# Attention and FFN on eight cores: the first two query tiles taken in two parts of the keys, and the VO matrix loaded ahead of the FFN weights

**Profile.** How to read it: one execution, slowest core, us unless ns; L and a number is a source line. 1 busy time by engine, 2 the same in 40 slices (tenths; PEclk the granted TensorE clock), 3 DMA queues, 4 the chain that set the end, 5 groups by cost and what they waited for, 6 DMA issues and landing times.

```text
span 465.5 us, 7070 instructions; the slowest of 8 cores (462.2 to 465.5 us)
## 1 busy us (share of the span) xinstructions
PE 410.6 (88%) x1994; PEld 189.7 (41%) x1994; DVE 280.6 (60%) x667; ACT 154.4 (33%) x279; POOL 63.0 (14%) x60
## 2 busy tenths in 40 slices
PE   0277775876979999999999999999999999999985
PEld 0244442332434444444444444444444444444432
DVE  2778953851575656666566657574847574723564
ACT  0378884161664140404040404040404041300110
POOL 5566770185000000000000000000000000000000
PEclk9998899797989999999999999999999999999998
DMA  8999992997538293947465564637382829385123
GB/s 203 320 337 330 302 291 53 185 165 122 101 24 159 55 171 68 161 79 148 86 141 105 122 120 107 129 99 130 99 136 92 149 81 134 101 198 97 23 68 136
DMA packets 112565, 65.47 MB, mean 141 GB/s; under 512 B 102032, under 2 KB 102032, under 8 KB 112528
## 3 DMA queue, kind: packets, MB, share of 16 engines
q1 hardware_dynamic: 111344, 62.67, 59.3%
q0 software_dynamic: 1184, 2.36, 3.5%
HBM read 34.08 MB, written 8.39 MB: 91 GB/s over the span
## 4 chain that ended last, share of the span: by engine, by line
PE 79%; DMA 6%; issue 5%; ACT 5%; DVE 4%; SPq 0%; DVEq 0%; ACTq 0%
PE pb L574 46%; PE pb L599 12%; PE pb L619 10%; PE pb L566 5%; PE pb L556 3%; DMA PT<-P 3%; DMA W<-xb 3%; ACT PT L455 2%; PE pb L547 2%; PE pb L630 1%; ACT lnv L445 1%; ACT xkT L460 1%; DVE S L289 1%; DVE mv L276 0%; SPq L154 0%
## 5 line engine op out<-in xcount | busy, mean ns | idle before, releaser
L574 PE MATMUL pb<-xn,PT 128*128 128x512 bf16 x1024 | 261.4, 384 | 11.0 <-DMA PT<-P 11.0
L574 PEld LDWEIGHTS pb<-xn,PT 128*128 128x128 bf16 x1024 | 100.7, 99 | 135.8 <-issue 17.8
L289 DVE TENSOR_SCALAR_CACHE_REDUCE S<-pb 128x512 f32<-128x512 f32 x128 | 87.9, 691 | 101.8 <-PE pb L566 100.1
L491 ACT CAST O<-pb 128x512 bf16<-128x512 f32 x32 | 18.7, 585 | 215.9 <-PE pb L574 215.9
L484 ACT ACTIVATE P<-S,nm 128x1024 bf16<-128x1024 f32 x64 | 72.7, 1136 | 24.9 <-DVE nm L294 24.9
L599 PE MATMUL pb<-VOc,OT 128*128 128x512 bf16 x256 | 75.6, 381 | 0.0
L566 PE MATMUL pb<-xkT,xqT 66*128 66x512 bf16 x128 | 49.0, 386 | 6.0 <-DVE S L289 2.8
L547 PE MATMUL pb<-ident,xn 128*128 128x128 bf16 x256 | 22.3, 244 | 29.4 <-POOL xn L244 16.8
L270 DVE BATCH_NORM_STATS2 st<-W 128x6 f32<-128x512 f32 x52 | 33.8, 664 | 9.8 <-DMA W<-xb 9.4
L599 PEld LDWEIGHTS pb<-VOc,OT 128*128 128x128 bf16 x256 | 25.3, 99 | 31.0 <-issue 1.1
L619 PE MATMUL pb<-wq,aqT 128*128 128x512 bf16 x128 | 35.8, 379 | 0.0
(11 more groups left out here) (61 smaller groups left out, 230.2 us busy)
## 6 DMA issues: line engine op xcount, KB each, us to landing
W<-xb SPq DMA_DIRECT2D x36, 512.0 KB, 7.2
hx<-xb SPq DMA_DIRECT2D x12, 512.0 KB, 6.4
y<-W SPq DMA_DIRECT2D x9, 512.0 KB, 7.1
W<-wt SPq DMA_DIRECT2D x8, 512.0 KB, 5.8
y<-hx SPq DMA_DIRECT2D x6, 512.0 KB, 6.0
VOc<-vo POOLq DMA_DIRECT2D x1, 2048.0 KB, 19.5
PT<-P SPq DMA_TRANSPOSE x64, 3.3
OT<-O SPq DMA_TRANSPOSE x32, 3.1
```

The lines of the kernel that those rows point to most:

```text
L289: e.tensor_scalar(out=S[:, 512 * j:512 * j + 512], in0=pb[s_bank(s)][:], scalar1=1.0, scalar2=None, op0=OP.mult, op1=OP.max, accum_out=pma ...
L574: last = e.matmul(pb[h][:], PT[t % 2][:, 128 * kb:128 * kb + 128], xn[:, 1024 * kb + 512 * h:1024 * kb + 512 * h + 512], start=(kb == 0), ...
```

**Old kernel.**

- three runs: 467.04, 471.76, 490.32 us
- median: 471.76 us
- the profiled execution, its own time: 467.09 us
- its span on the slowest core (all cores 462.2 to 465.5): 465.5 us
- busy: TensorE, VectorE, ScalarE, GpSimd: 88%, 60%, 33%, 14%
- mean granted TensorE clock on that core: 0.967
- TensorE idle, by what ended it: GpSimd's xn at the start; ScalarE's PT copies; DMA transposes PT<-P: 16.8; 12.4; 11.0 us

**Reference program.**

```
x  : 4 batches x 4096 tokens x 1024; Q, K: 64 x 1024; VO, weight: 1024 x 1024
n  = layernorm(x)
x  = x + softmax((n Q^T)(n K^T)^T / sqrt(1024)) @ (n VO)
n2 = layernorm(x)
w_scale = mean(|weight|) + 1e-8;  w = clip(round(weight / w_scale), -1, 1)
a_scale = max(|n2|, per row) + 1e-8;  a = round(clip(n2 / a_scale * 127, -128, 127))
out = x + (a @ w^T) * w_scale * a_scale / 127
```

**Change tried.**

- Query tiles 0 and 1 are taken in two parts, A (keys 0 to 2047) and B (keys 2048 to 4095). Part A is exponentiated with the maximum of its own scores. ScalarE evicts its product, times alpha = exp(max of A - max of all), to OA in float32; VectorE adds it to part B's product (`combine`) and writes O. Row sums are combined with the same alpha.
- The first 16 of the 32 products of part A of tile 0 stand behind the transposes of the last four token tiles, four behind each; after the loop the phases are A0 (its rest), A1, B0, B1, then tiles 2 to 15 as before. Part A's transposed exponentials lie in wq, which the FFN weights use later.
- Token tile 31 is normalised on VectorE instead of GpSimd, and the transposes of tiles 29 and 31 are evicted by VectorE instead of ScalarE.
- VO is loaded by GpSimd's queue ahead of the normalising of tile 28; three weight tiles are loaded behind the transposes of tile 0, five behind those of tile 1.
- The VO products of tiles 0 and 1 and the weight sums move back, and each FFN tile stands one query tile later; in the tail four FFN tiles (11 to 14) instead of three stand ahead of the last one. Scores use two PSUM banks throughout. The score operands have 64 rows instead of 66.

```diff
-S_LAG = 7
-S_STEP = {min(4 * j + 7, NT): j for j in range(NG - 1)}
...
-PAIRS = []
-for t in range(1, NQ):
-    PAIRS.append(("V", t - 1, 2))
-    if 0 <= t - 2 <= FF_LAST:
-        PAIRS.append(("F", t - 2, 4))
-PAIRS += [("F", 12, 4), ("V", 15, 2), ("F", 13, 6), ("F", 14, 4), ("F", 15, 2)]
+NE = 2
+S_LOOP = {7: (0, 0), 11: (0, 1), 15: (0, 2), 19: (0, 3), 23: (0, 4), 27: (0, 5), 30: (1, 0), 31: (1, 1)}
+S_LAG = 5
+S_AFTER = [(0, 6), (1, 2), (1, 3), (0, 7)]
+S_AT = {("A", 0, 6): (1, 4), ("A", 0, 7): (1, 5), ("A", 1, 0): (1, 6), ("A", 1, 1): (1, 7)}
+S_AT.update({("A", 1, 2 + p): (2, p) for p in range(4)})
+S_AT.update({("A", 1, 7): (2, 4), ("B", 0, 0): (2, 5), ("B", 0, 1): (2, 6), ("B", 0, 2): (2, 7)})
+S_AT.update({("B", 1, 1 + 2 * p): (3, p) for p in range(4)})
+S_AT.update({("", 2, p): (3, 4 + p) for p in range(4)})
+S_AT.update({("", 2, 7 + p): (4, p) for p in range(8)})
+S_AT.update({("", 3, 4 + p): (5, p) for p in range(8)})
+S_AT.update({("", t, 1 + p): (t + 2, p) for t in range(4, NQ - 2) for p in range(8)})
+PHASES = [("A", 0), ("A", 1), ("B", 0), ("B", 1)] + [("", t) for t in range(2, NQ)]
+S_ORDER = [S_LOOP[i] for i in sorted(S_LOOP)] + S_AFTER
+S_ORDER += [S_AT[(k, t, p)] for k, t in PHASES for p in range(16) if (k, t, p) in S_AT]
+S_POS = {u: n for n, u in enumerate(S_ORDER)}
+V_AT = {("B", 1, 2 + c): (0, c) for c in range(6)}
+V_AT.update({("", 2, c - 6): (0, c) for c in (6, 7)})
+V_AT.update({("", 2, 5 + c): (1, c) for c in range(DC)})
+V_AT.update({("", t, 2 + c): (t - 1, c) for t in range(3, NQ) for c in range(DC)})
+FF_LAST = NQ - 6
+F_AT = {("", t + 3, 8 + j): (t, j) for t in range(FF_LAST + 1) for j in range(DC)}
+WTOT_AT = ("", 2, 3)
+PAIRS = [("V", t, 2 if t else 4) for t in range(NQ - 1)] + [("F", t, 4) for t in range(FF_LAST + 1)]
+PAIRS += [("F", 11, 4), ("V", 15, 2), ("F", 12, 6), ("F", 13, 4), ("F", 14, 0), ("F", 15, 2)]
...
+        OA = [wq[:, 5120:7168].bitcast(F32), wq[:, 1024:3072].bitcast(F32)]
+        PTA = [wq[:, 1024 + 2048 * t:1024 + 2048 * (t + 1)] for t in range(NE)]
...
+        EXPS = [(0, 0), (0, 1), (1, 0), (1, 1), (0, 2), (0, 3), (1, 2), (1, 3)]
+        EXPS += [(t, q) for t in range(NE, NQ) for q in range(4)]
+        EXP_POS = {u: n for n, u in enumerate(EXPS)}
...
-            for q in range(4):
-                turn_p(0, q)
+            turn_p(0, 0)
+            turn_p(0, 1)
+            turn_p(1, 0)
+            turn_p(1, 1)
+            turn_p(0, 2)
+            turn_p(0, 3)
+            for j in (2, 3, 4):
+                weight(j)
+            turn_p(1, 2)
+            turn_p(1, 3)
+            for j in (5, 6, 7, 0, 1):
+                weight(j)
             load(0)
             load(1)
             turn_o(0, 0)
-            for q in range(4):
-                turn_p(1, q)
-            for t in range(1, NQ):
+            turn_p(2, 0)
+            turn_p(2, 1)
+            turn_o(0, 1)
+            turn_p(2, 2)
+            turn_p(2, 3)
+            turn_o(1, 0)
+            for t in range(2, NQ):
                 turn_o(t - 1, 1)
-                if t >= 2:
+                if t >= 4:
                     turn(t - 2)
                 if t + 1 < NQ:
                     for q in range(4):
                         turn_p(t + 1, q)
-                if t >= 2:
-                    load(t)
-                if 0 <= t - 3 <= FF_LAST:
-                    store(t - 3)
+                load(t)
+                if t == 3:
+                    turn(0)
+                    turn(1)
+                if 0 <= t - 4 <= FF_LAST:
+                    store(t - 4)
                 turn_o(t, 0)
             turn_o(NQ - 1, 1)
             turn(NQ - 2)
+            store(11)
...
-            for i in range(NT):
+            for i in range(NT - 1):
+                if i == NT - 4:
+                    e.wait_ge(d_x[(NT - 1) % NX], 16 * ((NT - 1) // NX + 1))
+                    e.dma_start(out=VOc[:].rearrange("p (c f) -> p c f", f=1024),
+                                in_=vo.rearrange("(c p) f -> p c f", p=128)).then_inc(d_vo, 16)
                 e.wait_ge(d_x[i % NX], 16 * (i // NX + 1))
                 e.wait_ge(v_nmr, i // 2 + 1)
                 e.tensor_scalar(out=xn[:, 1024 * i:1024 * (i + 1)], in0=xs[i % NX], scalar1=rstd[:, i:i + 1],
                                 scalar2=nmr[:, i:i + 1], op0=OP.mult, op1=OP.add).then_inc(g_xn, 1)
-            e.wait_ge(d_P[3], 16)
-            e.dma_start(out=VOc[:].rearrange("p (c f) -> p c f", f=1024),
-                        in_=vo.rearrange("(c p) f -> p c f", p=128)).then_inc(d_vo, 16)
...
             aggregate(NT - 1, both)
             shift(NT // 2 - 1)
...
+            normalise_last()
+            keep_scores(0, 5)
+            evict_xT(NT - 3)
+            keep_scores(1, 0)
+            evict_xT(NT - 1)
+            keep_scores(1, 1)
+            keep_scores(0, 6)
+            keep_scores(1, 2)
+            keep_scores(1, 3)
+            negmax_part(1)
+            keep_scores(0, 7)
             negmax(0)
+            for j in range(4, NG):
+                keep_scores(1, j)
+            negmax(1)
+            for j in range(NG):
+                keep_scores(2, j)
+            negmax(2)
+            def combine(t, h):
+                e.wait_ge(t_pv, 2 * t + h + 1)
+                e.wait_ge(a_oa, 2 * t + h + 1)
+                if t:
+                    e.wait_ge(d_O[h], 16 * t)
+                e.tensor_tensor(out=O[:, 512 * h:512 * h + 512], in0=pb[o_bank("B", t, h)][:],
+                                in1=OA[t][:, 512 * h:512 * h + 512], op=OP.add).then_inc(v_o, 1)
...
-            for j in (2, 3, 4, 5, 6, 7, 0, 1):
-                weight_abs(j)
+            combine(0, 0)
+            weight_abs(2)
+            weight_abs(3)
+            combine(0, 1)
+            weight_abs(4)
+            keep_scores(3, 0)
...
+            keep_scores(3, 4)
+            weight_abs(1)
+            for j in range(5, NG):
+                keep_scores(3, j)
+            negmax(3)
             settle()
             e.reduce_sum(out=wst[:, 0:1], in_=asum8[:], axis=AX).then_inc(v_wsum, 1)
-            for j in range(4):
-                keep_scores(1, j)
             weight_scale()
-            for j in range(4, NG):
-                keep_scores(1, j)
-            negmax(1)
-            for j in range(NG):
-                keep_scores(2, j)
-            negmax(2)
-            for t in range(1, NQ):
-                if 0 <= t - 3 <= FF_LAST:
-                    out_rows(t - 3)
+            row_inv(0)
+            chain(0)
+            for t in range(2, NQ):
+                if 0 <= t - 4 <= FF_LAST:
+                    out_rows(t - 4)
...
+                if i in (24, 26):
+                    exps(0, (i - 24) // 2)
                 if i >= 7 and i % 4 == 3:
                     evict_kq(i // 4 - 1)
             evict_xT(NT - 2)
-            evict_xT(NT - 1)
+            exps(1, 0)
+            exps(1, 1)
...
+            def factor(t):
+                e.wait_ge(v_nm, t + 1)
+                e.activation(out=alpha[:, t:t + 1], in_=nma[:, t:t + 1], func=AF.Exp, scale=-1.0,
+                             bias=nm[:, t:t + 1]).then_inc(a_alpha, 1)
+            def evict_first(t):
+                e.wait_ge(a_alpha, t + 1)
+                for h in range(2):
+                    e.wait_ge(t_pva, 2 * t + h + 1)
+                    e.activation(out=OA[t][:, 512 * h:512 * h + 512], in_=pb[o_bank("A", t, h)][:], func=AF.Copy,
+                                 scale=alpha[:, t:t + 1]).then_inc(a_oa, 1)
+            factor(0)
+            exps(0, 2)
+            exps(0, 3)
+            evict_first(0)
+            factor(1)
+            exps(1, 2)
+            exps(1, 3)
+            evict_first(1)
             for q in range(4):
-                exps(0, q)
-            evict_o(0, 0)
+                exps(2, q)
             for q in range(4):
-                exps(1, q)
-            evict_o(0, 1)
+                exps(3, q)
+            rstd2(0)
             for j in range(3):
                 weight_quant(j)
-            for q in range(4):
-                exps(2, q)
-            evict_o(1, 0)
+            evict_o(2, 0)
...
...
+            def pv(kind, t, pos):
+                half = 8 if kind == "" else 4
+                h = pos // half
+                first = 4 * (pos % half) + (16 if kind == "B" else 0)
+                stationary = PTA[t] if kind == "A" else PT[t % 2]
+                for kb in range(first, first + 4):
+                    if h == 0 and kb % 8 == 0:
+                        q = kb // 8
+                        if kind == "A":
+                            e.wait_ge(d_PA[t][q], 16)
+                        else:
+                            e.wait_ge(d_P[q], 16 * (t + 1) if q >= 2 else 16 * (t + 1 - NE))
+                    if kb == 0 and t > NE:
+                        e.wait_ge(a_o, 2 * (t - 1 - NE) + h + 1)
+                    elif kb == 0 and t == NE:
+                        e.wait_ge(a_oa, 3 + h)
```

(176 more changed lines are left out.)

141 lines of the change are left out of this document (73 added, 68 removed).

**Estimate beforehand.** TensorE, gapless from about 140 to 430 us, could gain only in waits, slow stretches and the tail: 22.0 us, less 4 for tile 0's O transpose and 2 for VectorE waits, net 16; 467.1 - 16 = 451 us, range 445 to 462.

**Outcome.** New time over old: 1.086, so slower.

The changed kernel takes 510.44 us (median of four runs, 507.07 to 510.67). Beside it the kernel before took 470.61 us. The ratio is 1.086, with a 95% interval of 1.077 to 1.095. The forecast was 451 us, with 445 to 462 as its range, so the time lies far outside it and on the other side. Executions in a slow state of the chip (490.32 us of the kernel before, and one of 537.54 us in a later experiment) are left out of the ratios but stand in the medians. The profiled execution has a span of 508.8 us on its slowest core, against 465.5 us.

A forecast was written before the change was run, and what follows sets the result against it.

The forecast's parts named there:

- does the same matmuls, so only its waits and its slow stretches there, and the tail, can give time: From about 140 to 430 us TensorE has no gap; only waits, slow stretches and the tail were counted as possible gains.
- Entry: Up to tile 0's other attention products: they start at 79.8 us instead of 83.5, with 16 products already done; gain 7.3 us.
- the forecast's own formula: Entry gain: old start minus new start of the other products, plus 3.6 us for 16 early products; 83.5 - 79.8 + 3.6 = 7.3 us.
- VO has landed: At tile 1's second parts: VO is loaded by then and 64 first-part products stand ahead, so the 6.44 us transpose wait goes.
- Tile 1's wait of 6.4 us and its slow restart: At tile 1: the 6.44 us transpose wait and some 1.9 us of eight slow products go; gain 8.3 us.
- The score waits: At 136 us: the 2.44 us wait and about 1.7 us slow restart go, as tile 0's VectorE chain comes later; gain 4.1 us.
- The O transpose of tile 0: Tile 0's O transpose, issued behind eight weight and two input loads: a loss of 4 us.
- The tail: At the end: a third FFN tile covers the wait for the last quantised tile; gain 2.3 us.
- The slow alternative named at 478 us: 10 us wait at the first FFN product, 12 us waits around tiles 0 to 2, entry gain only 3.6 us; slower: chance 0.05.

**Why the forecast was wrong.**

The change makes the kernel slower by 8.6%. **The main cause is a side edit: the score operands lost two of their 66 rows.** That edit alone, in the kernel before, took the time from 468.0 to 490.8 us; undone in the changed kernel, it took the time from 510.4 to 489.3 us. By the ratios to the kernel before, times 468 us, the loss of 40 us parts as follows, in the order in which the parts were undone: 20.0 us for the rows (1.086 to 1.043), 9.3 us for VO's load ahead of the first transposes (1.043 to 1.023), 4.8 us net for tile 0's O transpose behind 3.5 MB of loads (1.023 to 1.013), and 6 us that stay when all three are put right.

1. That TensorE "does the same matmuls, so only its waits and its slow stretches there, and the tail, can give time" from 140 us on. This is the step that failed. The matmuls are as many, 1994, but 128 of them have another shape. With 66 rows the weights of a score are loaded 0.21 us ahead of its matmul, under the one before. With 64 rows the load starts together with its own matmul, after 0.42 us in which the load path does nothing, and the load that follows is held in the same way. Each score then costs 0.20 us more (period 1.72 against 1.52 us) although the matmul itself is as long as before (0.39 against 0.38 us). TensorE stays "busy" all this time, so no wait of a matmul shows it; the row to look at is the weight load's, 125 waits for "issue" instead of 14. The forecast's sum had no term for it and gave no reason for that, though the shape stood in the diff. The Trainium skill, page "TensorEngine Tiling (Array Packing)", section "Tiling Modes", says that 64 rows are a tile mode of their own and that "Changing tiling mode (not just tile) drains the TensorE". The trace agrees with a drain at each side of a 64-row product, at 0.10 us each: the next matmul starts 0.32 us behind the score instead of 0.22, and the other half of the 0.20 us lies ahead of it. That 64 rows select this mode and 66 do not is what the two sizes run here suggest; no other size was run.

2. Entry, forecast as a gain of 7.3 us. The early products are done, but they and the rest came late: the last key projection ended at 89.4 us where I had put 74.3, and the other products began at 95.3 us where I had put 79.8. By the forecast's own formula that is 83.5 - 95.3 + 3.6 = a loss of 8.2 us. The first reason is VO. Its 2 MB were on their way from 63 to about 83 us, and the transpose issued at 65.3 us took 17.3 us to land instead of about 3. With 66 rows in both, and VO issued only after that transpose, the wait of 8.3 us went and the time fell by 10.3 us, from 489.3 to 479.0 us. I had counted VO's load as a gain where it left ("VO has landed") and given it no price where it went.

   The second reason lies in the token loop itself. Even with VO late, the projection ended at 80.7 us, 4.5 us after the one of before, where I had put an end 2 us earlier without a reason. Of these 4.5 us, 1.5 are already there at the fourth projection from the end (57.22 against 55.73 us), and no run says why. The next two steps from projection to projection take 8.2 and 7.6 us instead of 6.5 and 6.0: two exponentials of 1.15 us now stand between ScalarE's copies there, and the first four early products between TensorE's transposes. The other 12 early products stand ahead of the last projection, and TensorE is busy without a break from 71.2 us to its end. The forecast counted the 3.6 us of the early products as a gain and left them out of the projection's end. What each of these is worth was not separated.

   The wait for the last key group, 4.8 us, was foreseen: from the projection's end to the other products I had put 5.5 us, and it took 5.9. With 66 rows, the later VO and the earlier O transpose, evicting that group first took this wait away but changed the time from 474.9 to 474.4 us only. A wait of 4.5 us for a transpose of tile 1 came in its place; it took 8.0 us to land beside VO's transfer, where tile 1's transposes took 3.1 to 3.2 us in the changed kernel, with VO landed before them. So the later VO load held the next transposes instead; what that order is worth without it was not tried.

3. Tile 1's wait of 6.4 us and its slow restart, forecast as a gain of 8.3 us: right. The second part of tile 0 and of tile 1 start with no wait for a transpose. But the wait of the kernel before was, by its trace, VO's doing too. Its chain of waits has the transpose that tile 1 waited for as one piece:

```profile
98.31 10.10 DMA PT<-P
```

   GpSimd issued VO at 88.0 us there, and it took 19.5 us to land, so this piece lies within VO's transfer to its end. Read so, the change moved VO's price from tile 1 to tile 0, where the wait became 8.5 us.

4. The score waits, forecast to vanish (4.1 us): wrong. There are three of them, 6.7 us, instead of 2.8 us in two. Tile 0's long VectorE chain does come later, but the score copies again stand behind it (2.8 us at 160.6 us), and behind tile 1's chain too (2.4 us at 182.9 us). With 66 rows they are 10.1 us in four, with VO later as well 8.4 us in four, and with the O transpose ahead of the loads 11.9 us in five. They are the largest new waits in what remains at the end, 6 us over the kernel before; that they are its cause was not tried.

5. The O transpose of tile 0, forecast as a loss of 4 us: right in kind, too small. It landed after 12.4 us where the usual is 2.5 us, and TensorE waited 7.9 us. Issued ahead of the loads, in the kernel with 66 rows and the later VO, it landed in 2.4 to 2.6 us; but the kernel gained only some 5 us (1.023 to 1.013) where the wait gone was 8.3 us. The weight tiles then arrive later, VectorE sums them in another order, and TensorE's wait for VectorE's score copies grows from 8.4 to 11.9 us.

6. The tail, forecast as a gain of 2.3 us: right, and more. The wait of 2.3 us for the last rounded tile is gone, and the last 16 products take 3.61 us instead of 5.30. The granted clock is 0.50 from 458 to 460 us in the kernel before and 1.00 from 502 to 506 us in the kernel after.

The slow alternative named at 478 us was built on 10 us of wait for late quantised FFN weights. (Its terms, 467.1 + 10 + 12 = 489.1 us, lead to 478 only with some 11 us of gains, of which it names 3.6.) No matmul waited for quantised weights; the nearest waits are 3.5 us for the first tile of turned activations and 1.5 us for the sum of the weights. The measured time lies beyond even that case.

Waits also cost clock. In the kernel after, TensorE did nothing from 74.3 to 82.8 us. These stretches (us; then busy us and count by engine, granted clock, DMA share, GB/s) show the granted clock at 0.50, the lower of its two levels (1.2 GHz), right behind it:

```profile
72.00:76.00 4.00, 2.31 (x17) 1.11 (x14) 0.70 (x2) 1.59 (x2) 0.00 (x0) 1.00 1.10 143
76.00:80.00 4.00, 0.00 (x0) 0.00 (x0) 0.00 (x0) 0.00 (x0) 0.00 (x0) 0.55 1.14 195
80.00:84.00 4.00, 1.24 (x4) 0.43 (x5) 0.00 (x0) 0.00 (x0) 0.00 (x0) 0.50 0.36 46
84.00:88.00 4.00, 4.00 (x18) 1.72 (x17) 1.52 (x4) 0.00 (x0) 0.00 (x0) 0.67 0.00 0
```

The four products that follow the wait took 1.86 us instead of 1.03. This fits that taking away an 8.3 us wait, in the kernels with 66 rows, gave 10.3 us. The Trainium skill, page "TensorE: Matmul & The Clock Gate", section "HAM oscillation — how this bites in real kernels", tells of a wait for DMA after which the engine starts cold, that is, at the lower clock; the trace agrees here, with 0.50 behind the wait. The kernel before shows the same behind its 6.4 us wait: the granted clock is 0.50 from 108 to 112 us, and a group of four products takes 1.86 us.

**What to carry to other kernels.**

Go through a diff for changed operand shapes before adding up waits: a shape that costs 0.2 us in the steady part, 128 times, outweighs every wait of the entry, and it shows in the weight loads and in the period of a repeated group, not in TensorE's idle time. A load that is moved earlier needs a price as well as a gain; look for every small transfer on the critical path that is issued while it is under way, since here transposes of 3 us took 17 us beside 2 MB and 12 us behind 3.5 MB. When an edit only gives a wait another name, look first at how long the new transfer took: here it took 8 us instead of 3, beside a load that had been moved and not removed.

**What was not expected of the hardware.**

Two rows less made a matmul stream slower: 66 rows let the weight load run under the matmul before it, and 64 rows did not, for 22.7 us over 128 products among 1994, or 0.18 us each. In this stream, whose neighbouring products use all 128 rows, the padded contraction (ones against zeros) is the faster form. The case has only 64 and 66; sizes between or below were not tried.
